# A mixture-of-experts layer: the combine weight travels in the stored row, and the second choice is added by the gather

### What does this kernel compute?

```python
h = _layernorm(x, axis=-1) * (1 + ca) + sa
x = x + ga * _L0_attn_ref(h, L0_attn_w_qkv, L0_attn_w_o)
h = _layernorm(x, axis=-1) * (1 + cb) + sb
x = x + gb * _L0_ffn_ref(h, ...)

def _L0_ffn_ref(x, gate_w, w_gate, w_up, w_down, shgate_w, shw_gate, shw_up, shw_down):
    ...
    probs = jax.nn.softmax(logits.astype(jnp.float32), axis=-1)
    weights, indices = jax.lax.top_k(probs, K)                      # K = 2
    weights = (weights / weights.sum(-1, keepdims=True)).astype(x.dtype)
    combine = jnp.einsum('tk,tke->te', weights, onehot)
    g = jnp.einsum('td,edh->teh', xf, w_gate)
    u = jnp.einsum('td,edh->teh', xf, w_up)
    h = jax.nn.silu(g) * u
    out = jnp.einsum('teh,ehd,te->td', h, w_down, combine)
    sgate = jax.nn.sigmoid(xf @ shgate_w)[:, None]
    sh = jax.nn.silu(xf @ shw_gate) * (xf @ shw_up) @ shw_down
    return out + sgate * sh
```

### Which lines change?

- A row of `xs` has 257 elements in place of 256. The last one holds the combine weight of the choice for which the row was scattered, so the scatter goes in the order: all first choices of a group, then, after these have landed, POOL writes the second weights into the column, then all second choices.
- ScalarE multiplies a block's product by this column as it evicts it from PSUM, so that the rows of `ys` are weighted already. The ring of loaded blocks has 7 slots instead of 8, and a slot is free when the eviction has read the weight, not when the transposition has read the rows.
- The gather of the second choice adds to what the gather of the first has put into `y1`. It is issued three tiles behind it and waits for it.
- VectorE combines a batch (two tiles, 128x512) with 3 operations in place of a tile (128x256) with 4; the output is stored per batch. The iterations in which this happens are spread anew.

Of the new hunks, those with shapes, offsets and the views that only follow from the wider row are left out.

```diff
@@ -42,6 +43,7 @@
     SLOTS = 4
     NT = B * TT
     NT0 = (B - 2) * TT
+    GROUPS = ((0, NT0), (NT0, NT - NT0))
     CAP = B * S
     FIRST = -(-(2 * NT0 * P - E * (P - 1)) // P)
     BLOCKS = (2 * NT * P + E * (P - 1)) // P
@@ -160,7 +164,7 @@
         top = at("top", [P, 2, NT], CH + 2624)
         total = at("total", [P, NT], CH + 2752)
         rank = at("rank", [P, NT], CH + 2816)
-        weight = at("weight", [P, 2, NT], CH + 2880)
+        weight = at("weight", [P, NT], CH + 2880)
         sgate = at("sgate", [P, NT], CH + 3008)
         row = at("row", [P, 2, NT], CH + 3072)
         row_i = at("row_i", [P, 2, NT], CH + 3200, I32)
@@ -173,8 +177,8 @@
         bound = at("bound", [P, 2, NT], CH + 1216)
 
 
-        RING, Y_RING = 8, 8
-        xg = at("xg", [P, RING, D], EA)
+        RING, Y_RING = 7, 8
+        xg = at("xg", [P, RING, DW], EA)
         xT_hi = at("xT_hi", [P, 2, DC, P], EA + 8192, F32R)
         xT_lo = at("xT_lo", [P, 2, DC, P], EA + 10240, F32R)
         silu = at("silu", [P, 2, HS], EA + 12288)
@@ -184,7 +188,6 @@
         gb_rows = at("gb_rows", [P, B, D], EA + 33280)
         y_ring = at("y_ring", [P, Y_RING, D], WOH)
         y1 = at("y1", [P, NT, D], WOH)
-        y2 = at("y2", [P, NT, D], WOL)
 
 
         wmod_sb = x1[:, 0:DC * 6, :].rearrange("p a b -> p (a b)").rearrange("p (c n) -> p c n", c=DC)
@@ -312,7 +316,8 @@
         out_v = out.rearrange("b (t p) d -> p (b t) d", p=P)
         wqkv_v = w_qkv.rearrange("(c p) (a h d) -> h p a c d", p=P, a=3, h=NH)
         wo_v = w_o.rearrange("(h p) n -> h p n", p=P)
-        xs_v = xs.rearrange("(e p n) (k d) -> e p (n k) d", e=E, p=P, k=2)
+        xs_v = xs.rearrange("r d -> (r d)").rearrange("(p n k) -> p n k", p=P, k=P)
+        CLEARED = E * CAP * DW // P // P
         MODS = 6 * DC
 
         LAG = dict(scores=1, smax=1, exp=2, qsum_p=3, v=4, qsum=5, vals=5, split=6, wo=7)
@@ -349,7 +354,9 @@
         PLACE_AT = 13
         LIST_AT = {(14, 1): 0, (15, 1): 1}
         OUT_ROWS_AT = {(17, 1): 0, (18, 1): 1}
-        SUM_AT = {of_block[BLOCKS - 1] + 7 + t: t for t in range(NT)}
+        LAST_BLOCK = of_block[BLOCKS - 1]
+        SUM_AT = {LAST_BLOCK + i: b for b, i in enumerate((7, 9, 10, 11, 12, 14, 15, 16))}
+        SECOND_LAG = 3
 
         def turn(b, h, lag, stage):
             bb, g = (b, h - lag) if h >= lag else (b - 1, h - lag + NH)
@@ -384,8 +391,14 @@
                 sp.dma_start(slot[:, 3 * D:4 * D], wo_v[h]).then_inc(w_in[h % SLOTS], 16)
 
             def clear_rows(e):
-                sp.dma_start(xs_v[e],
-                             zeros[:].unsqueeze(1).to_broadcast([P, 2 * CAP // P, P])).then_inc(xs_clear, 16)
+                n = CLEARED // E
+                sp.dma_start(xs_v[:, bass.ds(n * e, n), :],
+                             zeros[:].unsqueeze(1).to_broadcast([P, n, P])).then_inc(xs_clear, 16)
+
+            def clear_rest():
+                n = CLEARED // E * E
+                sp.dma_start(xs_v[:, n:CLEARED, :],
+                             zeros[:].unsqueeze(1).to_broadcast([P, CLEARED - n, P])).then_inc(xs_clear, 16)
 
             def modulation_rows(b):
                 sp.dma_start(rowbuf[:].rearrange("p k d -> p (k d)"),
@@ -462,7 +476,7 @@
                     for t in range(NT0, NT):
                         sp.wait_ge(row_dma[t], 32)
                 if j >= RING:
-                    sp.wait_ge(xT_made, of_block[j - RING] + 1)
+                    sp.wait_ge(down_out, of_block[j - RING] + 1)
                 r = nc.sync.value_load(block_row[0:1, j:j + 1], min_val=0, max_val=E * CAP - P)
                 sp.dma_start(xg[:, j % RING, :], xs[bass.ds(r, P), :]).then_inc(xg_in[j % RING], 16)
 
@@ -479,10 +493,11 @@
                 store_rows(j)
                 if j + RING < FIRST or FIRST + RING <= j + RING < BLOCKS:
                     load_rows(j + RING)
-            for t in range(NT):
-                sp.wait_ge(x2_done, t + 1)
-                sp.dma_start(out_v[:, t, :], x1[:, t, :]).then_inc(out_done, 16)
-            sp.wait_ge(out_done, 16 * NT)
+            for b in range(B):
+                q = slice(TT * b, TT * (b + 1))
+                sp.wait_ge(x2_done, b + 1)
+                sp.dma_start(out_v[:, q, :], x1[:, q, :]).then_inc(out_done, 16)
+            sp.wait_ge(out_done, 16 * B)
 
         @block.tensor
         def _(pe):
@@ -938,11 +953,12 @@
                     act.wait_ge(row_dma[n], 32)
                     if n in (0, NT0):
                         act.wait_ge(gates_ready, 1 + (n > 0))
-                    nc.scalar.activation(hrow[:, n, :], y_ps, ACT.Copy,
+                    nc.scalar.activation(hrow[:, n, TOKEN], y_ps, ACT.Copy,
                                          scale=sgate[:, n:n + 1]).then_inc(down_out, 1)
                 else:
                     wait(act, ys_out[n % Y_RING], 16 * (n // Y_RING))
-                    copy(y_ring[:, n % Y_RING, :], y_ps).then_inc(down_out, 1)
+                    nc.scalar.activation(y_ring[:, n % Y_RING, :], y_ps, ACT.Copy,
+                                         scale=xg[:, n % RING, D:DW]).then_inc(down_out, 1)
 
             def iteration(i):
                 if i + 1 < NI:
@@ -1251,15 +1267,15 @@
                 elif part == 3:
                     largest(1, mk)
                     if w == 0:
-                        dve.wait_ge(xs_clear, 16 * E)
+                        dve.wait_ge(xs_clear, 16 * (E + 1))
                     tt(sel_r[:, q, :], sel[:, 0, q, :], sel[:, 1, q, :], ALU.add).then_inc(sel_done, 1)
                 else:
                     tt(total[:, q], top[:, 0, q], top[:, 1, q], ALU.add)
                     link(gate_chain, ts(rank[:, q], ex[:, :, E], 1.0, None, ALU.add))
                     nc.vector.reciprocal(sgate[:, q], rank[:, q])
                     link(gate_chain, nc.vector.reciprocal(total[:, q], total[:, q]))
-                    tt(weight[:, :, q], top[:, :, q], total[:, q].unsqueeze(1).to_broadcast([P, 2, n]),
-                       ALU.mult).then_inc(gates_ready, 1)
+                    tt(hrow[:, q, D], top[:, 0, q], total[:, q], ALU.mult)
+                    tt(weight[:, q], top[:, 1, q], total[:, q], ALU.mult).then_inc(gates_ready, 1)
 
             COUNT0, COUNT, FULL, CUM, BEFORE, TAKEN0, START0, KEY, NEAR, FAR, LIMIT, SPARE = (
                 vectors[:, k, :] for k in range(12))
@@ -1424,17 +1440,18 @@
                 m, k = max(rows), len(rows)
                 lo(fT_lo[0:m, i % 2, 0:k, :], fT_ps[0:m, 0:k, :], fT_hi[0:m, i % 2, 0:k, :]).then_inc(fT_lo_done, 1)
 
-            def add_products(t):
-
-                stt = nc.vector.scalar_tensor_tensor
-                dve.wait_ge(row_dma[t], 64)
-                dve.wait_ge(down_out, of_tile[t] + 1)
-                if t == 0:
+            def add_products(b):
+
+                q = slice(TT * b, TT * (b + 1))
+                for t in range(TT * b, TT * (b + 1)):
+                    dve.wait_ge(row_dma[t], 64)
+                dve.wait_ge(down_out, of_tile[TT * b + 1] + 1)
+                if b == 0:
                     dve.wait_ge(gb_in, 16)
-                link(sum_chain, stt(y1[:, t, :], y1[:, t, :], weight[:, 0, t:t + 1], hrow[:, t, :], ALU.mult, ALU.add))
-                link(sum_chain, stt(y1[:, t, :], y2[:, t, :], weight[:, 1, t:t + 1], y1[:, t, :], ALU.mult, ALU.add))
-                link(sum_chain, tt(y1[:, t, :], y1[:, t, :], gb_rows[:, t // TT, :], ALU.mult))
-                tt(x1[:, t, :], x1[:, t, :], y1[:, t, :], ALU.add).then_inc(x2_done, 1)
+                link(sum_chain, tt(y1[:, q, :], y1[:, q, :], hrow[:, q, TOKEN], ALU.add))
+                link(sum_chain, tt(y1[:, q, :], y1[:, q, :],
+                                   gb_rows[:, b, :].unsqueeze(1).to_broadcast([P, TT, D]), ALU.mult))
+                tt(x1[:, q, :], x1[:, q, :], y1[:, q, :], ALU.add).then_inc(x2_done, 1)
 
             def between(i, slot):
                 for n in LN7_AT.get((i, slot), ()):
@@ -1539,14 +1556,20 @@
                                         ALU.subtract).then_inc(eg_lo_done, 1)
 
             def scatter(n):
-                t, k = divmod(n, 2)
-                if t == 0 and k == 0:
-                    pool.wait_ge(rows_ready, 1)
-                    pool.wait_ge(hrow_done, B - 2)
-                    pool.wait_ge(xs_clear, 16 * E)
-                if t == NT0 and k == 0:
-                    pool.wait_ge(rows_ready, 2)
-                    pool.wait_ge(hrow_done, B)
+                w = max(w for w, (first, _) in enumerate(GROUPS) if 2 * first <= n)
+                first, size = GROUPS[w]
+                k, t = divmod(n - 2 * first, size)
+                t += first
+                if t == first and k == 0:
+                    pool.wait_ge(rows_ready, w + 1)
+                    pool.wait_ge(hrow_done, (first + size) // TT)
+                    pool.wait_ge(xs_clear, 16 * (E + 1))
+                if t == first and k == 1:
+                    for s in range(first, first + size):
```

(41 more changed lines are left out.)

### What did one profiled run look like?

The page is one execution under the profiler, slowest core; times in us unless marked ns, Lnnn a source line. Parts: engine busy times, 40 slices in busy tenths (PEclk is TensorE's granted clock), DMA queues, the critical chain, the costliest instruction groups (busy, mean ns, idle before and its releaser), DMA issues.

```text
span 767.9 us, 17435 instructions
## 1 busy us (share of the span) xinstructions
PE 692.2 (90%) x5372; PEld 677.3 (88%) x5372; DVE 562.2 (73%) x1412; ACT 436.5 (57%) x1328; POOL 380.9 (50%) x474
## 2 busy tenths in 40 slices
PE   5988999999999999999999999898555987999980
PEld 5888999999999999999999999898455976999980
DVE  5999778868868877877886887868633567554488
ACT  3877666666666666666666666556442553555440
POOL 3667554655565465565556556437775003000673
PEclk9999999999999999999999999978956899999995
DMA  7635004100400400400130044123233233342243
GB/s 249 180 111 167 3 1 116 36 2 19 120 14 0 137 14 0 126 24 0 36 100 14 0 123 126 46 79 102 76 107 145 70 96 111 98 124 77 78 138 122
DMA packets 74863, 61.18 MB, mean 80 GB/s; under 512 B 4576, under 2 KB 69232, under 8 KB 74808
## 3 DMA queue, kind: packets, MB, share of 16 engines
q1 hardware_dynamic: 71736, 52.11, 22.6%
q0 software_dynamic: 3072, 8.39, 3.3%
HBM read 32.28 MB, written 28.21 MB: 79 GB/s over the span
## 4 chain that ended last, share of the span: by engine, by line
PE 72%; DVE 15%; POOL 5%; issue 5%; DMA 1%; ACT 1%; SPq 0%; DVEq 0%; POOLq 0%; ACTq 0%
PE bank L493 50%; PE bank L678 5%; PE bank L680 4%; PE bank L679 4%; POOL xs L1550 2%; PE bank L735 2%; PE bank L626 2%; PE bank L627 2%; DVE probs L1122 2%; DVE psum L1129 2%; DVE smax L1113 1%; PE bank L697 1%; DVE qk_lo L1107 1%; POOL probs L1491 1%; DVE y L1435 1%
## 5 line engine op out<-in xcount | busy, mean ns | idle before, releaser
L493 PE MATMUL bank<-h_hi,wq_hi 128*128 (+1 forms) x768 | 222.8, 290 | 3.0 <-DVE h_lo L979 3.0
L493 PE MATMUL bank<-h_hi,wq_lo 128*128 (+1 forms) x768 | 220.2, 287 | 0.0
L493 PE MATMUL bank<-h_lo,wq_hi 128*128 (+1 forms) x768 | 220.1, 287 | 0.0
L1497 POOL TENSOR_TENSOR psum_lo<-psum,psum_hi 128x256 fp32r<-128x256 f32 x128 | 96.2, 752 | 140.3 <-ACT psum_hi L794 140.3
L493 PEld LDWEIGHTS bank<-h_hi,wq_hi 128*128 128x128 f32 x768 | 150.2, 196 | 3.4 <-issue 3.4
L493 PEld LDWEIGHTS bank<-h_hi,wq_lo 128*128 128x128 f32 x768 | 150.5, 196 | 0.0
L493 PEld LDWEIGHTS bank<-h_lo,wq_hi 128*128 128x128 f32 x768 | 150.4, 196 | 0.0
L1129 DVE SCALAR_TENSOR_TENSOR psum<-probs,rinv 128x256 f32<-128x256 f32 x128 | 96.1, 750 | 30.4 <-POOL probs L1491 29.3
L812 ACT ACTIVATE probs<-bank,smax 128x256 f32<-128x256 f32 x256 | 118.1, 470 | 0.0
L794 ACT ACTIVATE qsum<-bank 128x256 f32<-128x256 f32 x128 | 48.8, 381 | 113.9 <-PE bank L627 113.9
L1503 POOL TENSOR_TENSOR o_lo<-vals,o_hi 128x256 fp32r<-128x256 f32 x128 | 95.0, 742 | 24.3 <-ACT o_hi L794 24.2
(11 more groups left out here) (205 smaller groups left out, 1763.4 us busy)
## 6 DMA issues: line engine op xcount, KB each, us to landing
xs<-zeros SPq DMA_DIRECT2D x8, 2048.0 KB, 9.6
wraw<-in_w_qkv SPq DMA_DIRECT2D x48, 128.0 KB, 2.7
xg<-xs SPq DMA_DIRECT2D x39, 128.0 KB, 2.0
ys<-y_ring SPq DMA_DIRECT2D x39, 128.0 KB, 1.7
eg_raw<-in_w_gu SPq DMA_DIRECT2D x8, 352.0 KB, 3.1
x_ln<-in_x SPq DMA_DIRECT2D x8, 256.0 KB, 6.6
wraw<-in_w_o SPq DMA_DIRECT2D x16, 128.0 KB, 3.2
x_res<-in_x SPq DMA_DIRECT2D x8, 256.0 KB, 2.9
```

What stands on the lines that cost most here:

```text
L493: mm = nc.tensor.matmul(dst, lhs[k][i], rhs[k][j], start=start and k == 0 and m == 0, stop=stop and k == n - 1 and m == 2, skip_group_chec ...
L1497: nc.gpsimd.tensor_tensor(psum_lo[:, r, :], psum[:, r, :], f32(psum_hi[:, r, :]), ALU.subtract).then_inc(psum_lo_done, 1)
```

### What were the times without the change?

| | before |
|---|---|
| median time, us | 769.33 |
| time of the profiled execution, us | 769.67 |
| its span in the trace, us | 767.9 |
| mean granted TensorE clock | 0.955 |
| busy: PE / DVE / ACT / POOL | 90% / 73% / 57% / 50% |
| chain that ended last: PE / DVE / POOL / issue | 72% / 15% / 5% / 5% |
| scatters of L1550, first and last start, us | 511.8 and 641.5 |
| first block row tile read by PE, us | 593.9 |
| gathers of L1560, first and last start, us | 714.6 and 756.3 |

### What happened to the run time?

Change in run time: +1.4%.

| | before | after |
|---|---|---|
| median time, us | 768.94 (4 runs) | 779.7 (4 runs, 777.34 to 780.16) |
| ratio to before | 1 | 1.0137, 95% interval 1.0108 to 1.0166 |
| span of the profiled execution, us | 767.9 | 777.6 |
| mean granted TensorE clock | 0.955 | 0.956 |

The changed kernel is slower by 1.4%, some 10.5 us. The granted clock is the same, so the time is in waits and in the longer work of some engine.

What follows compares the result with a forecast made beforehand. The prediction took the gathers, no longer VectorE, to set the end, and the scatters to lie on the chain ahead of the first block: 769.3 - 3.9 + 3.0 = 768.4, plus 0.6 for adding gathers, 769.0 us, range 764.5 to 774.5.

Steps and rivals of the forecast that it cites:

- no difference: Whole kernel: time within 0.5% of before, chance 0.47, against 0.25 for faster and 0.28 for slower.
- keep their pitch: Tail: the 32 gathers still start 1.35 us apart, so the last lands at 759.2 us.
- 0.6 us added for the add: Gathers: allowance of 0.6 us in the sum for gathers that add, which no profile row prices.
- a tail 3.9 us shorter: Tail: gathers set the end, last combine ends at 761.6 us, store closes at about 764.0, 3.9 us less.
- the strongest way to the other side: Tail: adding gathers dearer by 0.3 us of POOL or queue for each of 16, 4.8 us, 773.5 us in all.
- three operations of 128x512 a batch: Tail, VectorE: about 0.68 us each, some 2.3 us with gaps where two tiles took 3.7, so it keeps up.
- The pause between first and second choices: Scatter before the expert stage, first group: POOL waits about 2.4 us and copies weights, about 3 us more ahead of first block.
- The pause in the second group: Scatter, second group: same pause, but its blocks are needed some microseconds after loading, so it should cost little.
- The ring of seven slots and the weighted eviction: Expert stage: seven slots and later release leave several items of slack; weighted eviction costs what the plain one did.

### Why was the prediction wrong?

The forecast was 769.0 us (range 764.5 to 774.5) with "no difference" as the likeliest case; the change took 779.7 us, against 768.94 before.

**The main cause: a gather that adds is dearer to issue than one that copies, and the change had made the gathers the end of the chain.** GpSimd spent 1.54 us on each of the 16 adding gathers and 1.01 us on a plain one, the 32 gathers stretched from 41.7 to 50.0 us from first to last start, and the last landed in 3.8 instead of 2.9 us. With the second gather copying into a tile of its own, and all order and waits kept, the stretch fell to 42.8 us and the time from 1.0137 to 1.0058 times that of before, which is 6 us. The adding gather put into the kernel before, with its order and wait but without the weight column, made the stretch 49.6 us and the time 4.05 us longer (772.42 against 768.37).

**The step that failed: the gathers "keep their pitch" of 1.35 us, with 0.6 us added for the add.** The pitch, from the start of one gather to the next, became 1.61 us. The prediction took the last landing as 759.2 us, the place of before, and so a tail 3.9 us shorter. The traces have the tail 5.3 us longer: 58.6 us from the first gather to the end instead of 53.3. Even without the add, with the second gather copying, the tail gained only 1.8 us (51.5), since it then has a fourth operation and the gathers still took 42.8 us. The prediction had named this risk as the strongest way to the other side, but sized it at 0.3 us a gather; it was 0.53, and it came on top of scatters that were mis-sized too. (The 773.5 us given for it is a slip: 4.8 us on 768.4 make 773.2.) No row of the profile had the price of an adding gather; the 0.6 us in the sum stood for what measured 7.2 us, the stretch with the add less the stretch without it.

**What was right in the tail.** VectorE had been behind the gathers (last landing 759.2, last operation until 765.7), and three operations of 128x512 a batch freed it: they took 0.69 us each, 0.68 expected, and from last landing to last operation 2.2 us passed instead of 6.5. That is a gain of 4.3 us, taken back twice over by the gathers ahead of it: 8.3 us more from first to last start and 0.9 more until the last landing. The larger last store closed the span 2.5 us after the last operation, 2.1 before.

**The pause between first and second choices: right, about 3 us.** In the trace GpSimd waited 2.33 us, copied in 0.20 and waited 0.81 for the copy. From the first scatter's start to the start of the last one ahead of the blocks passed 79.2 us with the pause, 76.2 without it and 76.5 in the kernel before. The time without the pause was 776.76 us; the times alone (ratio 1.0117 against 1.0137) don't separate it from nothing. The pause in the second group cost nothing visible, as forecast: TensorE never waited for the rows of those blocks. The prediction took the pause as the whole cost of the scatter stage; what it left out is the next term.

**The term that was missing: a row of 1028 bytes lands later than one of 1024.** The prediction priced the 257th element at nothing. In the change the last scatter ahead of the first block landed after 4.09 us, where it had taken 2.39, and this landing is on the chain: 1.7 us. The wider row alone in the kernel before raised the median landing of the scatters from 2.9 to 3.9 us, took 6.0 us for that last one, and cost 0.46% (0.24 to 0.69), some 3.5 us. Rows of 1008 and 960 bytes landed in 2.8 and 2.6 us and cost nothing measurable (ratios 1.0006 and 0.9992), so it isn't that rows leave multiples of 32 bytes or more; whether length above 1024 bytes, a unit of 8 or 16 bytes or the spacing of the source rows in SBUF does it stays open. The traces show where it hurts: scatters issued between 578 and 592 us, beside a 1 MB load that fills the DMA engines, landed in 7.3 us (median) with the wide row alone and in 2.9 before; the eight of the second group, without that load, in 3.5 and 2.4. The Trainium skill, in "DMA: Bandwidth & Descriptors", section Specifications, gives 512 B as the least transfer for full rate. By that rule a 1028-byte row would be as good as a 1024-byte one; the landings here say otherwise, and the measurement decides.

**The ring of seven slots and the weighted eviction: right, no visible cost.** TensorE waited for a row load only ahead of the first block, and the eviction with a weight took 474 ns instead of 384 on an engine that wasn't the limit there.

The parts come to the whole. From the first scatter's start to the first read of a block by TensorE passed 86.5 us instead of 82.1: 2.7 us of pause and 1.7 us of later landing. From there to the first gather it was 122.1 instead of 120.7 us, which proves nothing, since the kernel before with rows of 1008 bytes had 122.1 too. The tail, from the first gather to the end, grew by 5.3 us. Together that is 11.1 us; the profiled span grew by 9.7 because its first scatter happened to come 1.4 us earlier, and the time by some 10.5 us.

### What carries over to other kernels?

When a change relieves the engine that ends a chain, price what stands right behind it with every new feature that the change gives it: here a gather that adds. Folding an add into an indirect transfer took one operation of 0.69 us a batch off VectorE and put 2 x 0.53 us onto the engine that issues the transfers; where the issuing engine sets the pace, let the gather copy and let a vector engine add. That variant took back 6 us here; with pause and wide rows still in it, it stayed 0.58% slower than the kernel before. Before letting a value ride in a stored row, look whether the row leaves a size that the queue handled well, and whether its producer forces a wait into a stream of scatters. And look at what else is issued beside a transfer that the chain waits for: a load of 1 MB, not needed for another 150 us, stood among the last scatters here.

### What did the runs show of the hardware?

- An indirect gather of 128 rows of 1 KB that adds to its destination kept GpSimd for 1.54 us, a copying one for 1.01 us. It came with 144 packets in place of 48, each row of 1024 bytes being a packet of its own where a copying gather has four rows in one, and the gathers landed in 3.7 us (median of adding and copying ones together; the last, an adding one, 3.8) in place of 2.9. The Trainium skill says in "Perfetto Trace Analysis", section "DMA Instruction — SWDGE (GPSIMD)", that the profiled time of such an instruction is that of writing its descriptors and not that of moving data. This fits the trace: 1.54 us of instruction, 3.8 us until landing, and both grew with the packets. No run here shows the descriptors themselves.
- An indirect scatter of 128 rows landed in 2.6 to 2.9 us (median) with rows of 960, 1008 or 1024 bytes and in 3.8 to 4.0 with 1028, with the same 0.97 to 0.98 us of GpSimd each. In the second group, without a large load beside them, it was 2.4 to 2.6 us against 3.4 to 3.8. Among those issued from 578 to 592 us, beside a direct load of 1 MB, it was 2.9 to 3.6 us against 5.2 to 7.3.
- Waiting for a transfer issued four to seven gathers earlier cost the issuing engine next to nothing: 0.30 us of idle time stood before a gather with the wait as before one without it (0.54 us before the first).
